# Head of a post-norm layer: weight loads on a second DMA queue, casts moved between engines, dummy matmuls in the waits

**Trace summary.** One profiled execution on the slowest core, in us unless ns is written; L12 is line 12 of the kernel. 1 busy time (PEld: TensorE's weight loads), 2 busy tenths in 40 slices (PEclk: granted clock), 3 DMA queues, 4 the chain that ended last, 5 costly groups with the idle time before them and its releaser, 6 DMA issues.

```text
span 91.2 us, 1756 instructions; the slowest of 8 cores (89.8 to 91.2 us)
## 1 busy us (share of the span) xinstructions
PE 78.3 (86%) x608; PEld 59.4 (65%) x608; DVE 66.0 (72%) x115; ACT 54.1 (59%) x129; POOL 53.9 (59%) x89
## 2 busy tenths in 40 slices
PE   4917968699999999797799999999999999999800
PEld 1202334485688466576688798888898899889600
DVE  1028086799999999999979999429394367857770
ACT  5101763999979869943562675748520965795140
POOL 6303279689699829447826237696804218699650
PEclk9999589999999999999999999999999999999998
DMA  1879899100789940000000000000000000003306
GB/s 35 44 279 263 247 384 310 48 0 0 115 93 143 113 65 4 0 4 7 0 0 0 0 0 7 0 0 0 0 0 7 0 0 0 0 0 121 116 13 217
DMA packets 5736, 6.01 MB, mean 66 GB/s; under 512 B 352, under 2 KB 5216, under 8 KB 5728
## 3 DMA queue, kind: packets, MB, share of 16 engines
q1 hardware_dynamic: 4400, 4.72, 18.1%
q0 software_dynamic: 1328, 1.18, 10.2%
HBM read 6.03 MB, written 1.05 MB: 78 GB/s over the span
## 4 chain that ended last, share of the span: by engine, by line
PE 46%; POOL 12%; DVE 10%; issue 9%; ACT 8%; DMA 8%; SPq 2%; POOLq 1%; DVEq 0%; ACTq 0%
PE ps L443 11%; PE ps L440 11%; PE ps L457 9%; DMA qkv_st<-w_qkv_t 8%; PE ps L336 4%; POOL rqk L1056 4%; PE ps L377 3%; ACT junk_x L586 3%; POOL y_l L1076 3%; DVE cum_kv L798 2%; PE ps L372 2%; DVE rec L810 2%; PE ps L371 2%; POOL argqk L1053 2%; DVE num L817 1%
## 5 line engine op out<-in xcount | busy, mean ns | idle before, releaser
L810 DVE RECIPROCAL rec<-cum_w 128x256 f32<-128x256 f32 x8 | 13.9, 1733 | 0.0
L1085 POOL TENSOR_TENSOR h_l<-h,h_h 128x512 f16<-128x512 f32 x8 | 9.6, 1216 | 4.6 <-ACT h_h L641 4.6
L870 DVE SCALAR_TENSOR_TENSOR h<-ps,sil_gate 128x512 f32<-128x512 f32 x12 | 8.2, 684 | 5.6 <-PE ps L443 5.6
L634 ACT ACTIVATE sil_gate<-ps 128x512 f32<-128x512 f32 x12 | 7.2, 596 | 7.0 <-PE ps L443 6.8
L443 PE MATMUL ps<-x1T_l,gate_w 128*128 128x256 f16 x48 | 9.2, 273 | 0.0
L443 PE MATMUL ps<-x1T_l,up_w 128*128 128x256 f16 x48 | 9.2, 273 | 0.0
L440 PE MATMUL ps<-x1T_h,gate_w 128*128 128x256 f16 x48 | 9.2, 273 | 0.0
L440 PE MATMUL ps<-x1T_h,up_w 128*128 128x256 f16 x48 | 9.2, 273 | 0.0
L371 PE MATMUL ps<-y_h,swi_hi 128*128 128x256 f16 x32 | 7.6, 273 | 0.6 <-ACT y_h L615 0.6
L372 PE MATMUL ps<-y_h,swi_lo 128*128 128x256 f16 x32 | 7.6, 273 | 0.0
L457 PE MATMUL ps<-down_w,h_l 128*128 128x256 f16 x48 | 7.5, 273 | 0.0
(11 more groups left out here) (119 smaller groups left out, 229.1 us busy)
## 6 DMA issues: line engine op xcount, KB each, us to landing
x_in<-x SPq DMA_DIRECT2D x4, 256.0 KB, 8.2
qkv_st<-w_qkv_t SPq DMA_DIRECT2D x3, 256.0 KB, 5.3
xT_in<-x_t SPq DMA_DIRECT2D x3, 256.0 KB, 8.8
out<-o_sb SPq DMA_DIRECT2D x3, 256.0 KB, 2.2
swi_st<-w_swiglu_t SPq DMA_DIRECT2D x1, 512.0 KB, 9.1
gate_w<-w_gate_t POOLq DMA_DIRECT2D x1, 384.0 KB, 5.0
up_w<-w_up_t POOLq DMA_DIRECT2D x1, 384.0 KB, 7.3
down_w<-w_down_t POOLq DMA_DIRECT2D x1, 384.0 KB, 6.2
```

Source lines behind the costliest of these rows:

```text
L810: nc.vector.reciprocal(rec[:, g % 2, c, :], cum_w[:, g, c, :]).then_inc(rec_ready, 1)
L870: nc.vector.scalar_tensor_tensor(h[:, g % 2, jp], halves(GU_BANKS[k][1]), DEQ, sil_gate[:, g % 2, jp], ALU.mult, ALU.mult).then_inc(h_read ...
L1085: nc.gpsimd.tensor_sub(h_l[:, g % 2, 2 * jp:2 * jp + 2, :], h[:, g % 2, jp], h_h[:, g % 2, 2 * jp:2 * jp + 2, :]).then_inc(h_lo_pool, 1)
```

**Starting point.**

| what | value |
|---|---|
| time, median of 3 runs | 93.24 us (93.19 to 93.89) |
| profiled execution | 93.0 us, span 91.2 us on its slowest core |
| TensorE busy | 78.3 us (86%) |
| VectorE busy | 66.0 us (72%) |
| ScalarE busy | 54.1 us (59%) |
| GpSimd busy | 53.9 us (59%) |
| HBM read | 6.03 MB |

**Task.**

```python
# attention-like block, per batch row (T = 1024, D = 256)
qkv = rms_norm(x) @ w_qkv.T;  q, k, v = split(qkv, 3)
q, k = rms_norm(q), rms_norm(k)
w  = exp(k)
y  = cumsum(w * v) / (cumsum(w) + 1e-6) * sigmoid(q)
u, g = split(y @ w_swiglu.T, 2)
a  = x + (u * silu(g)) @ w_out.T
x1 = layernorm(x + a)
# feed-forward block, int weights times 1/127 (hidden = 768)
h   = silu(x1 @ wg.T) * (x1 @ wu.T)
out = layernorm(x1 + h @ wd.T)
```

**Modification.** It has six parts. The three loads of qkv weights are issued by ScalarE, ahead of its table load, instead of by SyncE between the loads of x. The high part of the v weights is cast by VectorE instead of ScalarE. The split of xT group 1 goes from VectorE to ScalarE (high) and GpSimd (low). VectorE's swiglu casts wait until both norm factors of group 0 are ready. GpSimd computes rx of group 0 before those factors and rx of group 1 after its factors. TensorE gets 12 dummy matmuls instead of 8 at the start and 3 + 4 + 4 more between its first stages, and the transposes of w of group 0 stand before the q and k matmuls of tile 2.

```diff
-WARM_UP = 8
+WARM_UP = 12
@@ SyncE
-            def load_qkv(name, c, cols):
-                sp.dma_start(qkv_st[:, c, cols], by_chunk(w_qkv_t)[:, c, cols]).then_inc(w_in[name], 16)
             sp.dma_start(xT_in[:, 0, rows(0)], by_chunk(x_t)[:, 0, rows(0)]).then_inc(first_xT_loaded, 16)
-            load_qkv("qk0", slice(0, 1), QK)
             sp.dma_start(xT_in[:, 1, rows(0)], by_chunk(x_t)[:, 1, rows(0)]).then_inc(xT_loaded[0], 16)
-            load_qkv("qk1", slice(1, 2), QK)
             load_x(0)
-            load_qkv("v", slice(0, KC), V)
             load_xT(1)
@@ TensorE
-            def warm_up():
-                pe.wait_ge(zeros_ready, 1)
-                for _ in range(WARM_UP):
+            def keep_warm(count):
+                for _ in range(count):
                     mm(ps[:, U_BANK, :], zeros[:, 0:P], zeros[:, :], start=True, stop=True)
@@ stage_a_qk_first
                 part(0, 0, low_x=True)
+                keep_warm(3)
                 pe.wait_ge(qk_hi_done, 2)
@@ order of TensorE
-            warm_up()
+            pe.wait_ge(zeros_ready, 1)
+            keep_warm(WARM_UP)
             stage_a_qk_first()
+            keep_warm(4)
             stage_a_v(0)
+            keep_warm(4)
+            stage_t_w(0)
             stage_a_qk(1, 0)
-            stage_t_w(0)
             stage_a_qk(1, 1)
@@ ScalarE
-            def v_hi_part():
-                act.wait_ge(w_in["v"], 16)
-                nc.scalar.mul(qkv_hi[:, :, V], qkv_st[:, :, V], WS).then_inc(v_hi_done, 1)
+            def load_qkv(name, c, cols):
+                act.dma_start(qkv_st[:, c, cols], by_chunk(w_qkv_t)[:, c, cols]).then_inc(w_in[name], 16)
@@ order of ScalarE
+            load_qkv("qk0", slice(0, 1), QK)
+            load_qkv("qk1", slice(1, 2), QK)
+            load_qkv("v", slice(0, KC), V)
             nc.scalar.preload_act_table(ACT.Exp)
             first_xT_hi_part()
             x_squares(0)
-            v_hi_part()
             qk_squares(0, 0)
             qk_squares(0, 1)
             tanh_exp(0, 0)
             tanh_exp(0, 1)
+            xT_hi_part(1)
+            x_squares(1)
             xT_hi_part(2)
-            x_squares(1)
@@ VectorE
             def swi_hi_part():
                 dve.wait_ge(w_in["swi"], 16)
+                dve.wait_ge(rqk_ready, TT)
                 nc.vector.tensor_scalar_mul(swi_hi[:, :, :], swi_st[:, :, :], WS).then_inc(swi_hi_done, 1)
+            def v_hi_part():
+                dve.wait_ge(w_in["v"], 16)
+                nc.vector.tensor_scalar_mul(qkv_hi[:, :, V], qkv_st[:, :, V], WS).then_inc(v_hi_done, 1)
@@ order of VectorE
             qk_lo_part(1)
-            xT_hi_part(1)
+            v_hi_part()
             v_lo_part()
-            xT_lo_part(1)
             swi_hi_part()
             swi_lo_part()
             kv_tiles(0)
@@ order of GpSimd
             rx_rows(0)
+            rx_power(0)
             rqk_tiles(0, 0, 1)
             rqk_tiles(0, 1, 2)
-            rx_power(0)
+            xT_lo_part(1)
+            rx_rows(1)
             xT_lo_part(2)
-            rx_rows(1)
+            rqk_tiles(1, 0, TT)
             rx_power(1)
-            rqk_tiles(1, 0, TT)
```

**Effect.** The edit cost 1.3% of the run time.

The changed kernel takes 94.59 us (94.51 to 94.79, four runs) against 93.32 us before (93.19 to 93.89, four runs): a ratio of 1.0127, with a 95% interval of 1.0082 to 1.0172. It is slower by 1.3%, where a gain of 1.1% was forecast.

What follows compares the result with a forecast made beforehand. VectorE was taken to bound the kernel from group 0's first kv product: norms at 13.7 us plus 1.9 of held casts gives 15.6 against 16.58, 1.0 us less; hence 92.2 us, range 91.5 to 93.0.

Steps and rivals of the forecast that it cites:

- the weights' earlier issue gives little; the transfers share the same engines: Qkv weight loads on their own queue: little gain, as transfers already run at 275 GB/s and share the same engines.
- The norms: Group 0's norm factors on GpSimd: end at about 13.7 us instead of 15.83, a gain of 2.1.
- The cost of the held casts: VectorE's swiglu casts wait for group 0's norms, taking 0.68 + 1.22 us before the kv product: 13.7 + 1.9 = 15.6.
- rx takes 0.69 in the gap before them: GpSimd, group 0: rx takes 0.69 us in the gap before the squares, which start at about 9.9 and 10.7.
- TensorE stays warm: TensorE at the start: it stays warm, so the squares start at about 9.9 and 10.7 us.
- Both streams gain alike: Group 1's norms, with the xT group 1 cast on ScalarE and GpSimd: end near 20.3 us instead of 21.35.
- The frame: VectorE bounds from 16.58 us; time moves as much as group 0's first kv product, if nothing behind it becomes late.
- The rival that the prediction named: Norms not earlier (queues delay x or clock stays low), casts push kv to 17.7: 94.4 us; slower by over 1%, 0.05.

**Why the prediction was wrong.**

The forecast was 92.2 us, 1.0 us less, because the norms of group 0 would come 2.1 us earlier and the held casts would give 1.1 of that back. Measured were 94.59 us, 1.3% slower. Here the norms are the norm factors of q and k that GpSimd computes, kv is the start of VectorE's first kv product of group 0, the held casts are VectorE's casts of the swiglu weights, and the squares of x, on ScalarE, start when the first x tiles have landed. Times count from the start of a core's span.

**The main cause is the second DMA queue, which makes the first x tiles land late on some cores.** With the three weight loads put back on SyncE's queue and everything else of the change kept, the kernel takes 0.9995 of before (0.9946 to 1.0045) instead of 1.0127 (1.0082 to 1.0172), and its slowest core 91.83 us instead of 92.83 (means over the runs). In the profiles the squares of x start at 8.69 to 9.63 us before, at 8.34 to 10.17 with the weights back, and at 8.00 to 11.21 with the change. The change moved the mean by 0.56 us (8.98 to 9.54) and the latest core by 1.6, and the slowest core's kv by 1.6 (16.58 to 18.19).

**The step that failed first: "the weights' earlier issue gives little; the transfers share the same engines".** The price put at little was 1.3%. That the engines are shared speaks for the loss, not for its absence. On one queue x had 1024 KB ahead of it and with itself, in the order of the program. On two, 768 KB of weights run beside it, and x, issued 0.9 us earlier, can have up to 1280 KB ahead of it and with itself; its squares start at the earliest at 8.00 and at the latest at 11.21. Two effects show. The first is the amount moved ahead of x: with all loads on one queue and x merely behind the v weights (1280 KB too), the squares started at 10.47 us on the mean instead of 9.20; its time, 1.0132 of before, rests on two runs, with an interval of 0.9966 to 1.0298 that still holds 1. The second is the spread over the cores: with the v weights alone back on the first queue, the mean start was 8.93 us but the latest 10.70, and the time 1.0053 (1.0009 to 1.0097). The rate at which a core received data shows it too. From 2 to 8 us the eight cores had 184 to 212 GB/s before and 181 to 216 with the weights back, but 167 to 250 after the change and 195 to 238 with the v weights alone back. With two queues the cores with the lowest rates are the ones whose x is late. Why one core and not another gets less is open. Open too is the price of the queue by itself: put alone onto the kernel before, it gave 0.999 (0.9916 to 1.0064) from three of ten runs, though its profile has the squares of x at up to 11.67 us. What is shown is its price with the other parts in place.

The Trainium skill, DMA: Bandwidth & Descriptors, section "Issuing engines are not separate DMA queues", says that DMAs started by the scalar, sync or gpsimd engine run on the same 16 engines and interleave, and that issuing from several saves only the sequencer's time. This case's trace agrees that it saved issue time, x going out at 1.64 instead of 2.57 us, and it shows a cost beside the saving: the squares of x started at 9.54 instead of 8.98 us on the mean of the cores, and at 11.21 instead of 8.96 on the slowest.

**The path through x was not in the sum at all.** The prediction let ScalarE's squares of q and k of the first tile start at about 9.9, when the cast of the v weights ahead of them was gone. After the change they followed x and its 0.8 to 0.9 us of squares without a break on five of eight cores, at 12.05 us on the slowest. The start of x sets the kernel's time: span minus x is 81.41 us on the mean after, and 81.34 before.

**The norms: right on the core that was read, too large for the rest.** The step was 15.83 to 13.7, a gain of 2.1 us. Counted from the squares of x, the slowest core of before, from which the step was read, had 6.87 us to the norms, the worst of eight; the mean was 5.79. After the change that same core takes 4.62, a gain of 2.25, but the mean is 4.85. So the mean gain is 0.94 us, and only part of it could count for the slowest core, which is another one in each execution: before it was slow by this chain, after by the landing of x.

**The cost of the held casts: right in size, on every core.** VectorE's casts of the swiglu weights now wait for the norms. From the norms to kv it takes 1.98 us instead of 0.85. Together with the 0.94 that makes 0.2 us more from x to kv (6.83 instead of 6.64, means), where the prediction had 1.0 less. All parts but the queue are thus worth nothing together that could be measured, as the ratio of 0.9995 (0.9946 to 1.0045) shows. Yet the wait is not a mistake: without it, the rest of the change kept, the kernel takes 1.0226 of before (1.0151 to 1.0302), against 1.0127 (1.0082 to 1.0172) with it. The casts then run beside GpSimd's power (1.68 us instead of 0.70), and VectorE, whose kv product starts 0.9 us earlier, waits behind it; from kv to the end it takes 76.47 us instead of 74.58.

The Trainium skill, SBUF — State Buffer, section "SBUF: two separate sides", says that VectorE and GpSimd share one pair of ports; a VectorE instruction with two inputs in SBUF, or a GpSimd instruction, holds it for its whole length while the other stands still. The trace agrees to 0.15 us: the power over 128 x 2 elements takes 0.70 us alone and 1.68 when it starts 0.1 us after a cast with two inputs that takes 1.23 us, where by that rule 1.13 of waiting and 0.70 of work would give 1.83 (an estimate).

**"rx takes 0.69 in the gap before them": wrong, the gap was gone.** Before, GpSimd waited 0.27 to 1.13 us for squares of q and k ahead of the first norm. After the change those squares follow x sooner, and GpSimd works without a break from the squares of x to the second norm on all eight cores, so rx ahead of the norms delays them by its length, less what waits there anyway. The cast of the v weights, now on VectorE, stands in the way as well: GpSimd's steps up to the end of rx take 1.7 to 2.3 us beside VectorE's casts of these weights, and 1.5 us in the kernel that has x behind the v weights, where these casts are over by then. With the weights back and rx behind the norms again, the kernel takes 0.9928 of before (0.9892 to 0.9964) instead of 0.9995, and the norms come 4.37 instead of 4.89 us after x. Of the gain that was forecast and is missing with the queue undone (0.9995 against 0.989), that is 0.67%, more than half, though the two intervals overlap by a little.

**TensorE stays warm: right on seven cores of eight.** The low clock was one of the two reasons that the prediction gave for the late norms (its row has seven matmuls in 3.17 us, not eight). Between 8.9 and 12.2 us five cores had a mean granted clock of 0.51 to 0.74 before (0.5 is 1.2 GHz, 1.0 is 2.4 GHz); after the change one had 0.55 and seven 1.00. The dummy matmuls were not tried alone, so what of this is theirs is argued, not shown. It bought little: the core at 0.55 took 5.00 us from the squares of x to the norms and the seven at 1.00 took 4.62 to 5.15, as GpSimd and not TensorE ends the chain.

**"Both streams gain alike": wrong.** The norms of group 1 were to end near 20.3 instead of 21.35 us. On the core that was read they ended at 21.45, on the slowest after the change at 23.61. It did not matter, as VectorE never waited for them.

**The frame held:** the time moves as the first kv product moves. On the slowest core VectorE has no wait between it and 45 us, before and after, and from kv to the end it takes 74.5 to 74.9 us on every core, before and after. It is not a law, though: with the weights back it was up to 75.44, all of it behind the last computing instruction, as the last stores landed up to 3.6 us after it instead of 2.7 to 3.0. The rival that the prediction named (the two queues delay x, and the held casts push kv to 17.7; 94.4 us) is what happened, to 0.2 us in time. That it fits so closely is in part luck: it left the norms at 15.83, and they came at 16.21, so that kv was at 18.19, 0.5 us later than it said. It stood with a chance of 0.05.

**What to carry to other kernels.**

When two loads are both needed early, what counts is the order in which their bytes arrive. A second queue gave that order away here and made the cores' shares of the data unequal, and the slowest core paid for the spread. Look at the spans of all cores over all runs: they showed the mean core at a loss of 0.3 us and the slowest at 0.9. Split a time that is the slowest core's into "up to the last load" and "after it" on every core before you size a gain; a gain read on the one slowest core is likely to be too large. Ahead of a small serial step on the bounding chain put nothing that can run under the next long operation, and check a removed wait by what it does behind the product, not only at its start.

**What the runs showed that had not been expected.**

With all head loads on one queue, the start of the squares of x differed between the cores by 0.9 (before), 1.8 (weights back) and 1.8 us (weights back, rx behind the norms); with loads on two queues by 3.2, 2.7, 4.5 and 3.4 us, although the mean was at times no later (8.94 us without the held casts, 8.98 before). One profile of each kernel is a small sample, and with x behind v on one queue it was 2.0. The rates from 2 to 8 us say the same: the cores lay 28 (before), 35 (weights back) and 24 GB/s (weights back, rx behind the norms) apart with one queue, and 83 (the change), 43 (v weights alone back) and 103 GB/s (casts not held) with two. Taking a wait away made the kernel about 1.0% slower, because the same work then ran beside another engine's short operations.
